# Attention scores and maxima with two heads side by side in TensorE's rows, and the offsets as small products of their own

## The chip, the cores and the metric

One core of a Trainium2 chip runs the whole program. Its engines run their own queues of instructions in order and wait for each other on semaphores: TensorE (products into PSUM), VectorE, ScalarE, GpSimd and SyncE, which here only issues DMA transfers. The metric is the device time of one execution in microseconds (us); lower is better.

## What is computed

The input is 8 blocks of 512 tokens with 256 features. Four residual layers follow each other: an attention with 16 heads of 16 features, causal, with a slope per head added to the scores (ALiBi); a mixture of 32 experts of which each token takes 6; a second attention, whose scores are multiplied by a decay over the distance; and the same mixture again. Each is preceded by a layer norm.

```python
# first attention, per block
q, k, v = proj(q_w), proj(k_w), proj(v_w)               # 16 heads x 16
scores = einsum('bhid,bhjd->bhij', q, k) / sqrt(16)
scores = where(causal, scores - distance * slope[head], -inf)
out = einsum('bhij,bhjd->bhid', softmax(scores), v) @ o_w
# second attention
scores = einsum('bhqd,bhkd->bhqk', qh, k_rec) / sqrt(256)
attn = softmax(scores * exp(-0.01 * abs(t[:, None] - t[None, :])))
```

## The kernel before

The program runs two stages, each an attention (function `attention`) with the routing of its mixture inside, then the experts of that mixture, and at the end the last sums. `attention` is called once with `decayed` false (tiles named `_a`) and once true (`_b`). It works in 8 rounds, one for each block of 512 tokens; a round has 4 groups of 4 heads, and a group has ND steps: 4 in the first attention (one for each block of 128 keys), 8 in the second, which takes keys after and before the query as two forms (`forms`), with different factors.

**Precision and stacks.** The q and k values are split into a high and a low half (`hi`, `lo`), stored to DRAM by SyncE (`store_halves`) and loaded back by it (`load_stack`) as stacks: rows are (half, feature), 64 rows for the four combinations, and columns are 4 heads of 512 tokens. Above the 64 rows a stack of `qst` and `kst` holds rows of offsets: in the first attention the slopes (`alibi`), ones, and the row maxima of the scores, in the second decay factors (`krow`) and the maxima. Rows between are zero, filled at the start by ScalarE (L971) and VectorE (L1371). So one product of 98 rows (first) or 104 rows (second) gives the scores less their maximum.

**A step.** TensorE's order in one step (`round_`, L917) is:

1. `scores`: for two pairs of heads, two products (L761) into the two banks of `sbank[pair]`, one head to a bank, then two masks (L764) onto the diagonal block. ScalarE takes the exponential (L1015) and frees the pair's bank (`p_ready`).
2. `pass1`: products of q and k (L741) of the group two ahead, 96 rows, for its maxima. 16 tiles a group, so 4 a step in the first attention and 2 in the second. Tile i has head i // 4 and query block i % 4; in the first attention it has (block + 1) x 128 columns, so a step has 128, 256, 384 and 512; in the second always 512. VectorE reduces each tile to row maxima (L1157), in the same order.
3. Once a group, `transpose_max` (L747) turns the maxima; they are split, stored to DRAM and loaded into the stack rows by SyncE (`load_max`, L515 and L520). The next group's first scores wait for that load (`m_in`).
4. The stages that `stages` lists for this step: projections for the next block (q, k, v; L720, L729), the output of the last one (oT, onT, y), its routing (rxT, rlog, rup, rrank, rdown).
5. `weigh` (L780): the weighted sums of the step before, four heads in four column tiles of 32, two passes each.

The products of 2, 3 and 4 take their PSUM banks from a ring of three, in an order written out by `plan_round`; `Ring.take` makes TensorE wait until the bank's last holder is read. For an L741 tile that is VectorE's maximum of the tile that had the bank before.

SyncE's queue is in order too. In a round it runs `load_max`, the stores of the next block's halves, and `load_stack` for the next groups, each behind the wait of the one ahead.

At the start, before round 0, `pass1` runs for two whole groups with only one `transpose_max` between.

Of the kernel before, what the change touches and what calls it, by code (L numbers as in the profile page):

```python
# [104 lines left out]
def attention(nc, sem, decayed, ident, identb, maskb, w_dram, tab, qk_dram, m_dram, x_dram, stacks, w_exp,  # L105
# [30 lines left out]
    ROWS = 104 if decayed else 98  # L136
# [6 lines left out]
    NMI = forms  # L143
# [99 lines left out]
    with ExitStack() as ctx:  # L243
# [24 lines left out]
        zero = sb("zero", [P, 1])  # L268
# [61 lines left out]
        fill_set = s("fill_set")  # L330
        q_filled = s("q_filled")
        k_filled = s("k_filled")
# [90 lines left out]
        TABS = 16 * G * (1 if decayed else 3)  # L423
# [12 lines left out]
        def _(sp):  # L436
# [27 lines left out]
            for g in range(G):  # L464
                if decayed:
                    sp.dma_start(kst[g][96:ROWS, :, :].bitcast(F32),
                                 tab["krow"].unsqueeze(1).broadcast_to([ROWS - 96, HG, L])).then_inc(tabs, 16)
                else:
                    if g == 0:

                        sp.wait_ge(q_filled, G)
                        sp.wait_ge(k_filled, 1)
                        sp.wait_ge(rows_out, 16 * len(tab["scratch"]))
                    sp.dma_start(kst[g][64:66, :, :].bitcast(F32),
                                 tab["alibi"][:, HG * g:HG * g + HG, :]).then_inc(tabs, 16)

                    for stack, row in ((qst[0][g], 64), (kst[g], 96)):
                        sp.dma_start(stack[row:row + 2, :, :].bitcast(F32),
                                     tab["ones"].unsqueeze(1).broadcast_to([2, HG, L])).then_inc(tabs, 16)
# [13 lines left out]
            def load_stack(n, r):  # L493
# [5 lines left out]
                heads = slice(HG * g, HG * g + HG)  # L499
# [196 lines left out]
        def _(pe):  # L696
# [214 lines left out]
            for i in range(HG * TB):  # L911
                pass1(ring_start, -1, 4, i)
# [935 lines left out]
```

## Time and profile before

| | us |
|---|---|
| median of 3 runs | 3004.35 |
| lowest, highest | 2991.01, 3014.0 |
| the profiled execution | 3009.85 |
| its span, first to last instruction | 3008.2 |
| first attention, rounds | 75 to 823 |
| first experts | 918 to 1271 |
| second attention, rounds | 1391 to 2468 |
| second experts | 2558 to 2925 |
| last sums | 2925 to 3008 |
| TensorE busy, share of the span | 2388.0, 79% |
| VectorE busy | 1615.6, 54% |
| ScalarE busy | 1202.9, 40% |
| GpSimd busy | 927.8, 31% |

The profile is that of one execution. PE is TensorE's product, PEld its weight load (they overlap), DVE VectorE, ACT ScalarE, POOL GpSimd, SPq SyncE's queue of DMA issues. A product's end is modelled, so products in a row overlap a little in the records; the distance from start to start is the better measure. PEclk is the clock granted to TensorE, as a share of 2.4 GHz; a slice at 0.5 ran at 1.2 GHz. An idle time is put down to what ended it.

### The profile page before, as it was taken

How to read it: one execution, taken by the hardware profiler on the slowest of the kernel's cores; microseconds unless marked ns; L12 is line 12 of the kernel's file. 1: busy time of each engine (PE TensorE's matmuls, PEld its weight loads, DVE VectorE, ACT ScalarE, POOL GpSimd, SP SyncE). 2: the span in 40 equal slices, each digit the busy share in tenths (PEclk: the TensorE clock that was granted, in tenths of full speed). 3: DMA queues.
4: the chain of work that ended last, by engine and by line, in shares of the span. 5: the costliest groups of instructions: out<-in, count | busy, mean ns of one | idle time of the engine just before them, and what ended most of it. 6: DMA issues, size and time to landing. Idle time of an engine off the chain costs nothing. (4 is left out here: it accounts for less than half of the span.)

```text
span 3008.2 us, 54323 instructions
## 1 busy us (share of the span) xinstructions
PE 2388.0 (79%) x15044; PEld 1628.4 (54%) x15045; DVE 1615.6 (54%) x5714; ACT 1202.9 (40%) x2439; POOL 927.8 (31%) x985
## 2 busy tenths in 40 slices
PE   4998888899837999827659888888789972899980
PEld 2555454455517999813324445444445541899970
DVE  4665555566524666535335555555456632566657
ACT  2333223233305666622324444343345530566650
POOL 0003303321444666610011314040403333466650
PEclk7998879889858999956869899897889996999995
DMA  5435424533485666575546556464646337666659
GB/s 152 109 91 152 129 70 135 150 104 98 134 282 181 192 187 188 163 195 117 111 88 125 159 118 177 98 180 87 171 90 175 113 132 243 223 192 187 191 165 371
DMA packets 294495, 467.98 MB, mean 156 GB/s; under 512 B 36168, under 2 KB 196056, under 8 KB 294312
## 3 DMA queue, kind: packets, MB, share of 16 engines
q1 hardware_dynamic: 226976, 314.42, 38.1%
q0 software_dynamic: 63120, 147.38, 16.9%
q10 hardware_dynamic: 4224, 4.19, 0.4%
q8 instruction: 67, 1.10, 0.2%
q14 instruction: 108, 0.88, 0.1%
HBM read 263.23 MB, written 202.72 MB: 155 GB/s over the span
## 5 line engine op out<-in xcount | busy, mean ns | idle before, releaser
L1015 ACT ACTIVATE pt_b<-s_b,sfac_b 128x512 f32<-128x512 f32 (+3 forms) x512 | 381.4, 791 | 431.8 <-PE s_b L764 428.8
L1537 POOL DMA_INDIRECT ys<-ey,eplace x448 | 432.3, 965 | 323.1 <-issue 186.9
L1157 DVE CUSTOM_DVE_ANT_0 r_b<-r_b,dwin_b 128x512 f32<-128x512 f32 x512 | 343.2, 716 | 277.5 <-PE r_b L741 267.1
L1568 PEld LDWEIGHTS ebg<-exT,ewup 128*128 128x128 f32 x3584 | 472.5, 193 | 31.6 <-DVE ewup L1639 6.7
L1568 PE MATMUL ebg<-exT,ewup 128*128 128x128 f32 x3584 | 477.3, 276 | 3.2 <-DVE ehT L1646 3.0
L1639 DVE COPY ewup<-w_exp 128x512 f32 x448 | 191.8, 428 | 322.7 <-PE ebg L1568 229.7
L761 PE MATMUL s_b<-stacks 104*128 104x128 f32 (+3 forms) x1024 | 295.5, 384 | 41.2 <-DMA stacks<-m 26.6
L741 PE MATMUL r_b<-stacks 96*128 96x512 f32 x512 | 209.7, 490 | 134.0 <-DVE mcol_b L1157 73.2
L1157 DVE CUSTOM_DVE_ANT_0 r_a<-r_a,cwin_a 128x128 f32<-128x128 f32 (+3 forms) x512 | 240.2, 515 | 129.4 <-PE r_a L741 110.5
L1015 ACT ACTIVATE pt_a<-s_a 128x1024 f32<-128x1024 f32 (+3 forms) x256 | 170.6, 702 | 282.5 <-PE s_a L764 281.7
L761 PEld LDWEIGHTS s_b<-stacks 104*128 104x128 f32 x1024 | 166.2, 204 | 196.2 <-issue 134.5
L1576 PE MATMUL eby<-w_exp,ehT 128*128 x896 | 268.6, 382 | 1.1 <-ACT ey L1613 1.1
L741 PE MATMUL r_a<-stacks 96*128 96x128 f32 (+3 forms) x512 | 173.0, 424 | 93.9 <-DVE mcol_a L1157 51.8
L1613 ACT ACTIVATE ey<-eby,ext 128x256 f32<-128x256 f32 x448 | 212.3, 474 | 83.6 <-PE eby L1576 74.8
L1559 PE MATMUL ebx<-ident,ext 128*128 128x128 f32 x896 | 173.1, 275 | 72.6 <-DMA ext<-xs 72.6
L656 POOL DMA_INDIRECT xs<-xr_b,idx_b x192 | 188.1, 979 | 135.3 <-DVE idx_b L1289 70.2
L656 POOL DMA_INDIRECT xs<-xr_a,idx_a x192 | 185.5, 966 | 131.1 <-issue 69.0
L780 PE MATMUL o_b<-pt_b,v_b 128*32 128x512 f32 (+3 forms) x2048 | 209.9, 484 | 1.4 <-ACT pt_b L1015 1.2
L1604 ACT COPY exT<-ebx 128x256 f32<-128x256 f32 x448 | 167.0, 373 | 72.5 <-PE ebx L1559 72.1
L1608 ACT ACTIVATE eth<-ebg 128x128 f32<-128x128 f32 x448 | 124.4, 278 | 147.8 <-PE ebg L1568 145.8
L741 PEld LDWEIGHTS r_b<-stacks 96*128 96x128 f32 x512 | 89.7, 212 | 153.0 <-DVE mcol_b L1157 87.6
L741 PEld LDWEIGHTS r_a<-stacks 96*128 96x128 f32 x512 | 93.4, 219 | 134.6 <-DVE mcol_a L1157 85.8
(292 smaller groups left out, 3426.0 us busy)
## 6 DMA issues: line engine op xcount, KB each, us to landing
stacks<-qk SPq DMA_DIRECT2D x320, 256.0 KB, 5.4
ext<-xs SPq DMA_DIRECT2D x448, 160.0 KB
w_exp<-ys SPq DMA_DIRECT2D x8, 3072.0 KB
xl_b<-ys POOLq DMA_DIRECT2D x42, 512.0 KB, 10.3
w_exp<-in_gu SPq DMA_DIRECT2D x4, 4096.0 KB, 27.4
qk<-hi_b SPq DMA_DIRECT2D x64, 256.0 KB
qk<-hi_a SPq DMA_DIRECT2D x48, 256.0 KB
qk<-lo_b SPq DMA_DIRECT2D x48, 256.0 KB
```

What stands on the lines that cost most here:

```text
L656: nc.gpsimd.indirect_dma_start(xs_dram, bass.IndirectOffsetOnAxis(ap=idx[:, i, k:k + 1], axis=0), xr[:, i, :], None).then_inc(sent, 16)
L741: nc.tensor.matmul(bank[:, 0:cols], qst[0][g][0:96, h, qb * P:(qb + 1) * P], kst[g][0:96, h, 0:cols], start=True, stop=True).then_inc(p1_m ...
L761: nc.tensor.matmul(sbank[pair][:, hh, q0:q1], kst[g][:, h, kb * P:(kb + 1) * P], qst[f][g][:, h, q0:q1], start=True, stop=False)
L780: mm = nc.tensor.matmul(obank[32 * h:32 * h + 32, q0:q1], v[:, kb, at:at + 32], pt[d % 2][h // 2][:, h % 2, q0:q1], start=d == 0, stop=d = ...
L1015: nc.scalar.activation(pt[d % 2][pair][:, :, q0:q1], sbank[pair][:, :, q0:q1], ACT.Exp, scale=sfac[:, f, kb:kb + 1] if decayed else 1.0).t ...
L1157: nc.vector.tensor_tensor_reduce(out=bank[:, 0:cols], in0=bank[:, 0:cols], in1=other, scale=1.0, scalar=LOW, op0=ALU.mult if decayed else ...
L1537: nc.gpsimd.indirect_dma_start(ys_dram, bass.IndirectOffsetOnAxis(ap=at, axis=0), y[q % NB][:], None).then_inc(y_out[q % NB], 16)
L1559: mm = nc.tensor.transpose(bx[q % 2][:, c, :], xt[q % NX][:, c * P:(c + 1) * P], ident[:])
L1568: mm = nc.tensor.matmul(bg[q % 2][:, half, :], wup[q % 2][:, (2 * c + half) * FI:(2 * c + half + 1) * FI], xT[q % 2][:, c, :], start=c == ...
L1576: nc.tensor.matmul(by[q % 2][:, :], hT[q % NH][:], w_exp[:, bass.ds(w + DC * 2 * FI, D)], start=True, stop=True).then_inc(y_mm, 1)
L1613: nc.scalar.activation(y[q % NB][:], by[q % 2][:], ACT.Copy, scale=xt[q % NX][:, bass.ds(column, 1)]).then_inc(y_ready, 1)
L1639: nc.vector.tensor_copy(wup[q % 2][:], w_exp[:, bass.ds(w, DC * 2 * FI)]).then_inc(wup_ready, 1)
```

## The change

Stacks get a new form: two heads side by side in the rows (0 to 63 and 64 to 127) and two in the columns, so a stack is half as wide. The offsets leave them: `qrow` (for each group) and `krow` (for each form) hold only the offset rows, once from row 0 and once from row 64. The zero rows and the fills that made them are gone, and the waits on those fills.

- A score pair is now four products: offsets of the low head (4 rows in the second attention, 18 in the first), product of the high head (64 rows), product of the low head, offsets of the high head. Each head's two add up in its own bank. The masks stay.
- A pair of maxima tiles is made together, one head of the low rows and one of the high: two products of 64 rows in the second attention; four in the first, with slopes of 16 rows. Both banks are taken before the first product.
- The order of tiles is now head pair, query block, side: in the first attention a step has 128, 128, 256, 256 columns and the next 384, 384, 512, 512.
- `load_stack` issues twice as many transfers of half the size; `load_max` two (NMI) in both attentions, each for one side.

```diff
-    ROWS = 104 if decayed else 98
+    NB = 4 if decayed else 18
-    NMI = forms
+    NMI = 2
         def stack(i):
-            return stacks[0:ROWS, i * HG * L:(i + 1) * HG * L].rearrange("p (h l) -> p h l", h=HG)
+            return stacks[:, i * 2 * L:(i + 1) * 2 * L].rearrange("p (h l) -> p h l", h=2)
+        qrow = [stack((forms + 1) * G + g) for g in range(G)]
+        krow = [stack((forms + 2) * G)[:, f, :] for f in range(forms)]
...
                 wait_alone(sp, pv_done, ND * (G * n + r - G + 1))
-                for d in range(2):
-                    for f in range(forms):
-                        sp.dma_start(qst[f][g][32 * d:32 * d + 32, :, :].bitcast(F32),
-                                     qk_rows(f, n_)[heads, 0:2].rearrange("h r d t -> (r d) h t")
+                for par in range(2):
+                    heads = slice(HG * g + par, HG * g + HG, 2)
+                    for d in range(2):
+                        at = 64 * par + 32 * d
+                        for f in range(forms):
+                            sp.dma_start(qst[f][g][at:at + 32, :, :].bitcast(F32),
+                                         qk_rows(f, n_)[heads, 0:2].rearrange("h r d t -> (r d) h t")
+                                         ).then_inc(st_ready[g], 16)
...
-                for f in range(forms):
-                    row = 96 + 4 * f
-                    sp.dma_start(qst[f][g][row:row + 2 * forms, :, :].bitcast(F32),
-                                 m_rows.rearrange("(h q) r t -> r h q t", q=TB)).then_inc(m_in, 16)
+                for par in range(2):
+                    row = 64 * par + NB - 2 * forms
+                    sp.dma_start(qrow[g][row:row + 2 * forms, :, :].bitcast(F32),
+                                 m_rows.rearrange("(p c) r t -> p r c t", p=2)[par]).then_inc(m_in, 16)
...
+            def halves(par):
+
+                return slice(64 * par, 64 * par + 64)
+
             def pass1(ring, n, r, i):
 
-                g, h, qb = r % G, i // TB, i % TB
+                g, h, qb = r % G, i // (2 * TB), i // 2 % TB
...
-                bank = ring.take(pe, ("p1", r, i), (p1_max, HG * TB * (G * n + r) + i + 1))
+                banks = [ring.take(pe, ("p1", r, i + par), (p1_max, HG * TB * (G * n + r) + i + par + 1))
+                         for par in range(2)]
                 cols = L if decayed else (qb + 1) * P
-                nc.tensor.matmul(bank[:, 0:cols], qst[0][g][0:96, h, qb * P:(qb + 1) * P],
-                                 kst[g][0:96, h, 0:cols], start=True, stop=True).then_inc(p1_mm, 1)
+                at = slice(qb * P, (qb + 1) * P)
+
+                def product(par, **order):
+                    return nc.tensor.matmul(banks[par][:, 0:cols], qst[0][g][halves(par), h, at],
+                                            kst[g][halves(par), h, 0:cols], **order)
+
+                def slopes(par, **order):
+                    rows = slice(64 * par, 64 * par + H)
+                    return nc.tensor.matmul(banks[par][:, 0:cols], qrow[g][rows, h, at], krow[0][rows, 0:cols], **order)
+
+                if decayed:
+                    for par in range(2):
+                        product(par, start=True, stop=True).then_inc(p1_mm, 1)
+                else:
+                    slopes(0, start=True, stop=False)
+                    product(1, start=True, stop=False)
+                    product(0, start=False, stop=True).then_inc(p1_mm, 1)
+                    slopes(1, start=False, stop=True).then_inc(p1_mm, 1)
...
-                    for hh in range(2):
-                        h = 2 * pair + hh
-                        nc.tensor.matmul(sbank[pair][:, hh, q0:q1], kst[g][:, h, kb * P:(kb + 1) * P],
-                                         qst[f][g][:, h, q0:q1], start=True, stop=False)
+                    def product(par, **order):
+                        nc.tensor.matmul(sbank[pair][:, par, q0:q1], kst[g][halves(par), pair, kb * P:(kb + 1) * P],
+                                         qst[f][g][halves(par), pair, q0:q1], stop=False, **order)
+
+                    def offsets(par, **order):
+                        rows = slice(64 * par, 64 * par + NB)
+                        nc.tensor.matmul(sbank[pair][:, par, q0:q1], krow[f][rows, kb * P:(kb + 1) * P],
+                                         qrow[g][rows, pair, q0:q1], stop=False, **order)
+
+                    offsets(0, start=True)
+                    product(1, start=True)
+                    product(0, start=False)
+                    offsets(1, start=False)
...
-            for g in range(G):
-                for f in range(forms):
-                    nc.scalar.copy(qst[f][g][64:ROWS, :, :].rearrange("p h t -> p (h t)"),
-                                   zero[64:ROWS, :].broadcast_to([ROWS - 64, HG * L])).then_inc(q_filled, 1)
...
-                h, qb = i // TB, i % TB
+                h, qb = i % 2 * 2 + i // (2 * TB), i // 2 % TB
...
-            nc.vector.memset(zero[:], 0.0).then_inc(fill_set, 1)
-            for g in range(G):
-                ms = nc.vector.memset(kst[g][64:96, :, :].bitcast(F32), 0.0)
-            ms.then_inc(k_filled, 1)
```

## Rows read from the trace of the kernel before

**Rows 1.** Windows: us, busy us by engine (count), PEclk, DMA share, GB/s.

```profile
75.00:823.00 748.00, 660.23 (x3635) 388.38 (x3633) 430.66 (x1691) 232.59 (x384) 172.71 (x195) 0.88 0.42 116
1391.00:2468.00 1077.00, 902.55 (x5687) 497.99 (x5686) 568.12 (x1786) 448.04 (x656) 233.32 (x243) 0.88 0.52 124
```

**Rows 2.** Timeline, TensorE, second attention: start us, length us, instructions merged, idle before.

```profile
1920.80 0.70 PE L741 MATMUL r_b<-stacks 96*128 96x512 f32 x2
1921.43 0.64 PE L780 MATMUL o_b<-pt_b,v_b 128*32 128x256 f32 x8
1922.00 0.44 PE L761 MATMUL s_b<-stacks 104*128 104x128 f32 x2
1922.28 0.29 PE L764 MATMUL s_b<-maskb,identb 128*128 128x128 bf16 x2
...
1926.82 0.85 PE L780 MATMUL o_b<-pt_b,v_b 128*32 128x384 f32 x8
1927.60 0.73 PE L761 MATMUL s_b<-stacks 104*128 104x512 f32 x2
1928.18 0.29 PE L764 MATMUL s_b<-maskb,identb 128*128 128x128 bf16 x2
...
1931.35 0.71 PE L741 MATMUL r_b<-stacks 96*128 96x512 f32 x2
1931.89 0.27 PE L747 MATMUL r_b<-ident,mpost_b 128*16 128x128 f32 x1
```

**Rows 3.** Timeline, TensorE, before the first round.

```profile
26.98 3.62 PE L729 MATMUL r_a<-wv_a,xT_a 128*128 128x256 f32 x16
...
32.05 1.99 PE L905 MATMUL s_a<-pt_a 64*128 64x256 f32 x8 [0.46 <-ACT pt_a L1060]
```

**Rows 4.** Timeline, one step of the first attention: maxima on VectorE, loads on TensorE.

```profile
150.25 0.41 PEld L741 LDWEIGHTS r_a<-stacks 96*128 96x128 f32 x3
...
150.73 0.30 DVE L1157 CUSTOM_DVE_ANT_0 r_a<-r_a,cwin_a 128x128 f32<-128x128 f32 x1 [0.82 <-PE r_a L741]
150.95 0.14 DVE L1157 DVE_READ_ACCUMULATOR2_ANT mcol_a<- 128x1 f32 x1
...
151.14 0.19 PEld L741 LDWEIGHTS r_a<-stacks 96*128 96x128 f32 x1 [0.47 <-DVE mcol_a L1157]
...
151.33 0.60 DVE L1157 CUSTOM_DVE_ANT_0 r_a<-r_a,cwin_a 128x384 f32<-128x384 f32 x1
...
151.84 0.73 DVE L1157 CUSTOM_DVE_ANT_0 r_a<-r_a,cwin_a 128x512 f32<-128x512 f32 x1
```

**Rows 5.** Waits: who waited for whom, us in total, times, longest us.

```profile
PEld r_a L741 <- DVE mcol_a L1157: 85.8, 119, 3.8
PEld s_b L761 <- ACT pt_b L1015: 52.4, 79, 6.3
...
PE r_a L741 <- DMA stacks<-qk: 35.6, 6, 13.0
```

**Rows 6.** Timeline, SyncE's stack loads and TensorE's wait, group 2 of a round.

```profile
2178.41 0.81 SPq L503 DMA_DIRECT2D stacks<-qk  x2
...
2180.91 0.50 SPq L506 DMA_DIRECT2D stacks<-qk  x1
...
2189.70 1.21 PE L741 MATMUL r_b<-stacks 96*128 96x512 f32 x2 [6.51 <-DMA stacks<-qk]
```

**Rows 7.** Timeline, VectorE at the start of both stages: the fourth filling, what follows.

```profile
7.88 1.76 DVE L1371 MEMSET stacks<- 32x2048 f32 x1 [0.38 <-issue]
...
10.02 1.40 DVE L1102 BATCH_NORM_STATS2 stats_a<-xl_a 128x6 f32<-128x256 f32 x4
...
1294.09 5.01 DVE L1385 TENSOR_TENSOR xl_b<-pt_b,xl_b 128x1024 f32<-128x1024 f32 x4 [5.93 <-DMA xa_b<-ys]
```

**Rows 8.** Timeline, VectorE's maxima before the second attention's first round.

```profile
1365.50 0.73 DVE L1157 CUSTOM_DVE_ANT_0 r_b<-r_b,dwin_b 128x512 f32<-128x512 f32 x1
...
1366.15 0.73 DVE L1157 CUSTOM_DVE_ANT_0 r_b<-r_b,dwin_b 128x512 f32<-128x512 f32 x1
```

More of the change, by code:

```diff
@@ L422, in attention @@
         LOADED = 16 * (4 + len(tables))
-        TABS = 16 * G * (1 if decayed else 3)
+        TABS = 16 * 2 * (forms if decayed else 1 + G)
         def x_rows(dram, n):
@@ L462, in _ @@
                 sp.dma_start(t_[:], tab[name]).then_inc(r_in, 16)
-            for g in range(G):
+            if not decayed:
+                sp.wait_ge(rows_out, 16 * len(tab["scratch"]))
+            for par in range(2):
                 if decayed:
-                    sp.dma_start(kst[g][96:ROWS, :, :].bitcast(F32),
-                                 tab["krow"].unsqueeze(1).broadcast_to([ROWS - 96, HG, L])).then_inc(tabs, 16)
-                else:
[L469 to L479, printed above, removed]
+                    for f in range(forms):
+                        sp.dma_start(krow[f][64 * par:64 * par + NB, :].bitcast(F32),
+                                     tab["krow"][f]).then_inc(tabs, 16)
+                else:
+                    sp.dma_start(krow[0][64 * par:64 * par + NB, :].bitcast(F32), tab["alibi"][par]).then_inc(tabs, 16)
+                    for g in range(G):
+                        sp.dma_start(qrow[g][64 * par:64 * par + H, :, :].bitcast(F32),
+                                     tab["own"][:, 2 * g:2 * g + 2, :]).then_inc(tabs, 16)
             def qk_rows(f, n):
@@ L907, in _ @@
                     mm.then_inc(kv_mm, 1)
-            pe.wait_ge(q_filled, G * forms)
-            pe.wait_ge(k_filled, 1)
             pe.wait_ge(tabs, TABS)
-            for i in range(HG * TB):
+            for i in range(0, HG * TB, 2):
                 pass1(ring_start, -1, 4, i)
             transpose_max(ring_start, -1, 4)
-            for i in range(HG * TB):
+            for i in range(0, HG * TB, 2):
                 pass1(ring_start, -1, 5, i)
@@ L930, in round_ @@
                                 pe.wait_ge(radded, 2 * (n - 1))
-                        for r, i in tiles(g, d, last):
+                        for r, i in tiles(g, d, last)[::2]:
                             pass1(ring, n, r, i)
@@ L1367, in stage @@
                     shared_add(ring, n - 1)
-            nc.vector.memset(zero[:], 0.0).then_inc(fill_set, 1)
-            for g in range(G):
-                ms = nc.vector.memset(kst[g][64:96, :, :].bitcast(F32), 0.0)
-            ms.then_inc(k_filled, 1)
             if begin:
@@ L1746, in hybrid_kernel @@
         kv_dram = [dram(f"kv{i}", [D, D]) for i in range(2)]
-        scratch = {n: dram(n, ins[n].shape) for n in ("krow", "alibi", "ones")}
+        scratch = {n: dram(n, ins[n].shape) for n in ("krow", "alibi", "own")}
         xs_dram = dram("xs", [XROWS, XW])
@@ L1792, in constants @@
     slope = (2.0 ** (-8.0 / H)) ** (np.arange(H) + 1)
-    t = {"ident": np.eye(P), "alibi": np.stack(split12(slope[:, None] * (j[None, :] - mid)))}
-    t["krow"], t["ones"] = np.zeros((8, L)), np.ones((2, L))
+    t = {"ident": np.eye(P), "alibi": np.ones((2, H + 2, L)), "own": np.zeros((H, H // 2, L))}
+    for h, parts in enumerate(zip(*split12(slope[:, None] * (j[None, :] - mid)))):
+        t["alibi"][h % 2, h // 2 * 2:h // 2 * 2 + 2] = parts
+        t["own"][h // 2 * 2:h // 2 * 2 + 2, h // 2] = 1.0
+    t["krow"] = np.zeros((2, 4, L))
     for f, sign in ((0, -1.0), (1, 1.0)):
         high, low = split12(np.exp(sign * LDECAY * (j - mid)))
-        t["krow"][4 * f:4 * f + 4] = [high, low, low, high]
+        t["krow"][f] = [high, low, low, high]
     t["cwin"] = np.zeros((P, L))
```

15 lines of the change are left out of this document (5 added, 10 removed).

## The prediction

> **What bounds the kernel now.** I read the windows by stage first [rows 1]. TensorE works 660 of the 748 us of the first attention's rounds and 903 of the 1077 us of the second's: both are its queue, run in order, so each term below asks what TensorE's queue does. The expert stages and the last sums (918 to 1271 and 2558 to 3008 us) are not touched. Then I read the timeline of TensorE in packed steps [rows 2] and at the start [rows 3], one step of the first attention with VectorE beside it [rows 4], the waits [rows 5], and three places where another queue decides [rows 6 to 8]. In [rows 2] the reader sees steps of the second attention without idle time: two score groups (L761, then its masks, L764), two products for maxima (L741), a weighing (L780). In [rows 4] he sees a step of the first attention that does stop: the load of the fourth L741 product waits for the first maximum.
>
> **What a product costs.** Two score products of 128 columns last 0.28 us until the masks start, two of 512 columns 0.58 us [rows 2]: 0.30 us for 768 columns, 0.39 ns a column, and 0.18 us fixed, mostly the first weight load. Rows of the operand do not count: eight products over 64 rows take 1.99 us, sixteen over 128 rows 3.62 us, 0.25 and 0.23 us each for 256 columns [rows 3]. So the cut from 104 or 98 rows to 64 saves nothing by itself; what it can give is that two products in different rows run at once. The trace of before has no such pair. It has the same thing in columns: L780 gives each of four heads 32 columns, and its eight passes of 384 columns take 0.78 us (1926.82 to 1927.60), where one after the other, at 0.23 us for 256 columns, they would take 2.8 us. That is nearly four at a time. I take it that halves of the rows do the same; the other end, no overlap, is a rival. The Trainium skill, "TensorE: Matmul & The Clock Gate", Part 3: Packing small matmuls, says that products in different row groups run concurrently, 3.07 times faster for four tiles of 32 rows; no run here shows it for rows. By it the scores' term below is 0 and rival 2 falls away.
>
> **Scores.** 768 groups of two products (two a step: 8 steps, 4 groups and 8 rounds in the second attention, 512; 4 steps in the first, 256) become four: offsets low, product high, product low, offsets high. With overlap that is two streams again: 0. Without it, two more streams of 320 columns on average, 0.25 us a group, 192 us. A gain here is bounded by the load inside the 0.18 us, and is a rival too.
>
> **Maxima of the second attention.** Two L741 products of 512 columns take 0.54 us before an untiled successor (1931.35 to 1931.89); overlapped, 0.20 us less. 30 groups of 8 pairs lie in the rounds: 240 x 0.20 = 48 us, 55 at the 0.88 clock of [rows 1]. Not all arrives. TensorE's score loads already wait 52 us for ScalarE [rows 5], which a shorter pair lengthens; and before group 2 of a round TensorE waits for offsets and stacks (6.51 us in [rows 6]), so time saved in the group ahead falls into that wait. Ends 0 and -55; I take half: **-27 us**.
>
> **Maxima of the first attention.** Here each pair is four products, slopes and product crosswise: no stream less. But two edits change the waits. First, a pair takes both banks before it issues anything, and there are three: the next pair needs the bank of this pair's first tile, so its maximum, where a tile used to need that of three tiles back. Second, the order changes from 128, 256, 384, 512 columns in each step to 128, 128, 256, 256 and 384, 384, 512, 512 in turn. From [rows 4]: load of the first tile to the start of its maximum 0.48 us; 128 columns of maximum 0.22 us, 384 0.51 (151.33 to 151.84), and 512 0.65 [rows 8]; accumulator read 0.14; release 0.05. Before: fourth load 0.89 us after the first, then 0.11 + 0.20 of load and stream: 1.20 us. After, small step: 0.48 + 0.05 for the second stream + 0.22 + 0.14 + 0.05 = 0.94, then 0.11 + 0.20: 1.25. Large step: 0.48 + 0.25 + 0.51 + 0.14 + 0.05 = 1.43, then 0.11 + 0.40: 1.94. Mean 1.60, so 0.40 more a step; seven full rounds and half of the last are 120 steps: **+48 us**. The nearest row is the present wait there, 86 us on the loads [rows 5]; ends 20 and 65. Queued behind is all that TensorE does next, scores included. Stages that take the second pair's bank in a large step wait as well: that maximum ends about 3.0 us after the first load, and TensorE is there after 1.94 plus some 0.5 us of the stage's first bank. q, onT, rxT, rup and rdown meet it, some 2.5 us a round, seven rounds: **+18 us** (0 to 30). Against that, five rounds already wait for stacks (35.6 us less the 13.0 of the start [rows 5]); six of the lengthened steps lie between the projections that start that chain and its end, 2.4 us a round: **-12 us** (0 to -20).
>
> **Start of both stages.** The filling with zeros goes. In the first stage VectorE's fourth filling ends at 9.64 us and the statistics start at 10.02 [rows 7]; the inputs must land too, so of the 8 us I take **-3 us** (0 to -8). In the second VectorE afterwards waits 5.93 us for gathered rows [rows 7], so the fill is covered: 0; without that cover it would be 8 us. The first 32 tiles of each stage have nothing between them. In the second VectorE runs them 0.65 us apart [rows 8]; in pairs, a product of 0.6 us at the lower clock (2189.70, two in 1.21 us) and the release stand between, some 0.3 us more a pair. 32 pairs, part of it hidden by the load of the first offsets: **+7 us** (0 to 13).
>
> **DMA issues.** Stack loads double in number at half the size: 6 to 12 a group, 4 to 8 in the first attention. SyncE spends 0.4 to 0.5 us on each [rows 6], 2.6 us more a group. What hides it: the sixth is issued by 2181.4 and the product that waits for it starts at 2189.7, so landing sets the end, and the bytes are the same. Behind them on SyncE is the next load of offsets, needed a group later. **+3 us** (0 to 36, if 2.6 us showed in each of 14 rounds). The offsets' loads become two of half the size in the second attention, two for one in the first: 0.4 us of issue a group, in the same 36.
>
> Sum: -27 + 48 + 18 - 12 - 3 + 7 + 3 = +34 us on the profiled execution of 3009.85 us, whose span is 3008.2. That execution is 5.5 us over the median of 3004.35 us, so the median goes to about 3040 us (+1.2%). With the terms towards their ends but not all at once, 2990 to 3085.
>
> **Rival 1: a change of tile height empties TensorE.** L741 takes 0.63 us when L780 follows (1920.80 to 1921.43) and 0.54 when L747 follows [rows 2]: entering the column tiles costs 0.09 us, and after it a weight load is exposed. A score group would then have four changes (full to 32 rows, 64, 32, full) in place of at most one, with offsets and products one after the other: 4 x 0.09, three loads of 0.1, one more stream of 0.12, less 0.15 that is paid today: 0.63 us, x 768 = 484 us. The first attention's maxima, 240 pairs at about 0.6 us: 144; the second's lose 0.2 each: 48. With the +34: 710 us, **3715 us**. For it: those 0.09 us. Against it: L747, 16 columns wide, follows L741 without any of it, so a narrower product alone does not empty the array, and nothing in the trace changes the height. The Trainium skill, "TensorEngine Tiling (Array Packing)", Tiling Modes, says that changing the tiling mode, not just the tile, drains TensorE; by it this rival would be the forecast. The trace agrees for columns, at 0.09 us a change; no run here shows it for rows.
>
> **Rival 2: no overlap between the halves,** or of the weight loads only. Streams add up: 192 us in the scores, 60 in the first attention's maxima, and the 27 us of gain go: 34 + 279 = 313, some **3318 us**; with loads alone one after the other about half, 3180. For it: no two products in different rows stand in the trace. Against it: the columns.
>
> **Rival 3, on the other side: the first load of a score group is hidden.** With four products in two halves, the next group's first load, into rows that the last product doesn't use, could run ahead. Price 0.1 us x 768 = 77 us: **2965 us**; from 45% of that hidden the change is no loss. Against it: the masks (L764) stand between, use all rows and take only 0.1 us.
>
> **Chances.** Forecast 0.53, rival 1 0.19, rival 2 0.16, rival 3 0.12. The range 2950 to 3335 us takes in the forecast and rivals 2 and 3 and leaves out rival 1. The forecast's own range is 2990 to 3085. One per cent, about what a measurement of this kernel can tell from no change, ends at 2974 and 3034: faster 0.10 (most of rival 3), same 0.28 (under half of the forecast, the rest of rival 3), slower 0.62.
>
> **What would show it.** Right: the two products of a pair of maxima start some ns apart in the second attention, whose steps are 0.2 us shorter; in the first attention a wait for VectorE's maxima inside every step, longest where columns are 384, its total over 130 us. Rival 1: about 0.1 us between offsets and product and between product and mask, and a second attention of over 1350 us. Rival 2: four score products spread evenly. Rival 3: score groups shorter than 0.28 and 0.58 us before the masks. I am wrong in the mechanism if the first attention isn't longer, and in the size if its pairs' wait is hidden by stages that were waiting anyway.

## The result and the profile after

The changed kernel takes 4271.97 us (median of four, 4258.18 to 4286.56) beside 3007.99 us for the kernel before: 1.422 times as long (interval 1.414 to 1.430). The prediction was 3040 us, with a range up to 3335. Its first rival, named at 3715 us, has the mechanism, and the time lies beyond that too.

The windows by stage of the changed kernel, first attention's rounds and second's, with the columns of [rows 1]:

```profile
75.00:1404.00 1329.00, 1281.88 (x4640) 650.43 (x4640) 468.85 (x1726) 245.27 (x387) 175.46 (x198) 0.65 0.23 65
1968.00:3715.00 1747.00, 1670.22 (x6693) 784.58 (x6693) 572.75 (x1784) 476.77 (x656) 233.24 (x242) 0.62 0.31 76
```

748 us became 1329 and 1077 became 1747. By its records TensorE works nearly all of it (1282 and 1670 us), so the loss is not waiting. And the granted clock is 0.65 and 0.62, where it was 0.88: in most of each stage it stands at 1.2 GHz.

What TensorE does with its time shows in its timeline in the second attention (start us, length us, line, operation, tile, count). The columns are those of [rows 2]:

```profile
2014.35 0.50 PE L782 MATMUL s_b<-stacks 4*128 4x512 f32 x1
2014.77 0.50 PE L777 MATMUL s_b<-stacks 64*128 64x512 f32 x2
2015.21 0.50 PE L782 MATMUL s_b<-stacks 4*128 4x512 f32 x1
2015.64 0.29 PE L790 MATMUL s_b<-maskb,identb 128*128 128x128 bf16 x2
2015.85 0.50 PE L745 MATMUL r_b<-stacks 64*128 64x512 f32 x2
2016.29 0.64 PE L806 MATMUL o_b<-pt_b,v_b 128*32 128x128 f32 x8
2016.86 0.79 PE L782 MATMUL s_b<-stacks 4*128 4x512 f32 x1
2017.58 0.80 PE L777 MATMUL s_b<-stacks 64*128 64x512 f32 x2
2018.31 0.79 PE L782 MATMUL s_b<-stacks 4*128 4x512 f32 x1
2019.03 0.39 PE L790 MATMUL s_b<-maskb,identb 128*128 128x128 bf16 x2
2019.35 0.79 PE L782 MATMUL s_b<-stacks 4*128 4x512 f32 x1
```

A score group of 512 columns goes from offsets (4 rows, L782) to the pair of products (64 rows, L777), back to offsets and on to the masks (128 rows, L790). At 2.4 GHz it takes 1.50 us (2014.35 to 2015.85); the group of the same shape in [rows 2] takes some 0.68 us (0.58 to its masks, and about 0.10 for them). From one height to the next it takes 0.42 to 0.44 us. The next step falls to 1.2 GHz, and the same group takes 2.49 us (2016.86 to 2019.35). The pair itself does what the change wanted: two products of 512 columns (L777 x2, L745 x2) are done in the time of one; in the trace the second starts 3 ns after the first.

The span grew by 1248 us, the time from the first matmul to the last by 1251. This can be split by summing, over all matmuls of both traces, the distance from one start to the next (a wait counts to the instruction ahead of it). The last column is the share of that time whose matmul started at 1.2 GHz:

| instructions | before, us | after, us | difference | share at 1.2 GHz, before and after |
|---|---|---|---|---|
| scores and masks | 489 | 1340 | +851 | 0.21, 0.70 |
| maxima | 491 | 614 | +123 | 0.24, 0.76 |
| weighing, not changed | 327 | 390 | +63 | 0.18, 0.69 |
| all others, not changed | 1598 | 1812 | +215 | 0.17, 0.44 |

Two thirds are in the scores. The last two rows hold the same instructions in both kernels: 278 us that they take longer, with the share at the lower clock. With the mean time of each of their forms at either clock, that share comes to some 320 us, an estimate; their waits got some 50 us shorter.

### The profile page after: what moved, and what is told of

Its sections match the earlier page's. It is cut to its first block and busy times, and to the rows that moved or that the text cites. A ratio compares the mean times of both kernels' runs of the same rounds, so it can differ in the third digit from the quotient of the medians.

```text
span 4256.5 us, 59262 instructions
## 1 busy us (share of the span) xinstructions
PE 3786.3 (89%) x17092; PEld 2180.4 (51%) x17093; DVE 1640.6 (39%) x5704; ACT 1220.0 (29%) x2427; POOL 926.5 (22%) x985
## 5 line engine op out<-in xcount | busy, mean ns | idle before, releaser
L1033 ACT ACTIVATE pt_b<-s_b,sfac_b 128x512 f32<-128x512 f32 (+3 forms) x512 | 406.8, 794 | 1010.4 <-PE s_b L790 1010.1
L782 PE MATMUL s_b<-stacks 4*128 4x128 f32 (+3 forms) x1024 | 554.0, 541 | 6.2 <-issue 6.2
L782 PEld LDWEIGHTS s_b<-stacks 4*128 4x128 f32 x1024 | 249.3, 243 | 372.1 <-issue 306.1
L750 PE MATMUL r_a<-stacks 16*128 16x128 f32 (+3 forms) x512 | 287.6, 562 | 54.5 <-DVE mcol_a L1175 42.2
L777 PE MATMUL s_b<-stacks 64*128 64x128 f32 (+3 forms) x1024 | 278.4, 541 | 0.0
L806 PE MATMUL o_b<-pt_b,v_b 128*32 128x512 f32 (+3 forms) x2048 | 273.6, 618 | 0.8 <-ACT pt_b L1033 0.8
L782 PE MATMUL s_a<-stacks 18*128 18x256 f32 (+3 forms) x512 | 268.2, 524 | 0.0
L745 PE MATMUL r_b<-stacks 64*128 64x512 f32 x512 | 182.5, 709 | 88.5 <-DVE mcol_b L1175 61.9
L750 PEld LDWEIGHTS r_a<-stacks 16*128 16x128 f32 x512 | 127.4, 249 | 169.7 <-issue 105.8
L782 PEld LDWEIGHTS s_a<-stacks 18*128 18x128 f32 x512 | 120.1, 235 | 177.2 <-issue 158.7
```

The lines of the kernel that those rows point to most:

```text
L750: return nc.tensor.matmul(banks[par][:, 0:cols], qrow[g][rows, h, at], krow[0][rows, 0:cols], **order)
L777: nc.tensor.matmul(sbank[pair][:, par, q0:q1], kst[g][halves(par), pair, kb * P:(kb + 1) * P], qst[f][g][halves(par), pair, q0:q1], stop=F ...
L782: nc.tensor.matmul(sbank[pair][:, par, q0:q1], krow[f][rows, kb * P:(kb + 1) * P], qrow[g][rows, pair, q0:q1], stop=False, **order)
L806: mm = nc.tensor.matmul(obank[32 * h:32 * h + 32, q0:q1], v[:, kb, at:at + 32], pt[d % 2][h // 2][:, h % 2, q0:q1], start=d == 0, stop=d = ...
L1033: nc.scalar.activation(pt[d % 2][pair][:, :, q0:q1], sbank[pair][:, :, q0:q1], ACT.Exp, scale=sfac[:, f, kb:kb + 1] if decayed else 1.0).t ...
```

## The experiments

Three theories stood at the start. Theory 1: each change of tile height costs TensorE a fixed time. Theory 2: the few rows of the small products are what costs, through the clock. Theory 3: the pairs' waits for banks make the loss. The edits are shown shortened, with lines joined. The windows shown below run from the first weighing to the last of each attention, first attention first. With that cut the kernel before and the changed one read:

```profile
85.00:811.00 726.00, 642.10 (x3581) 376.55 (x3580) 422.97 (x1675) 228.62 (x378) 163.62 (x185) 0.89 0.42 115
1400.00:2457.00 1057.00, 891.95 (x5642) 489.36 (x5642) 559.22 (x1760) 445.57 (x650) 223.68 (x232) 0.89 0.52 124
```

```profile
105.00:1394.00 1289.00, 1251.17 (x4559) 634.16 (x4557) 453.58 (x1676) 239.04 (x378) 166.41 (x188) 0.65 0.23 65
1979.00:3708.00 1729.00, 1661.36 (x6660) 778.15 (x6658) 564.16 (x1760) 474.03 (x650) 226.63 (x235) 0.62 0.31 76
```

**Products grouped by height.**

```diff
-offsets(0, start=True); product(1, start=True); product(0, start=False); offsets(1, start=False)
+offsets(0, start=True); offsets(1, start=True); product(0, start=False); product(1, start=False)
```

The slopes and products of the first attention's maxima are grouped in the same way.

> The changed kernel with one edit: in every score group both offset products come first, then both 64-row products, then the masks (before the edit: offset, product, product, offset), and in the first attention's maxima both slope products come ahead of both 64-row products. The work is the same; a score group goes through three changes of tile height instead of four. Theory 1 (each change of height empties TensorE and shows the weight load, about 0.2 us at 2.4 GHz and 0.3 us at 1.2 GHz beside the columns of one product): a group of 256 columns falls from 1.15 to about 0.83 us at the full clock and from 1.84 to about 1.33 us at half, the kernel by 250 to 390 us plus some 80 us of the maxima, to about 3,800 to 3,950 us. Theory 2 (small products are dear in themselves, by their few rows): the same small products run, so the time stays within 60 us of 4,270. Theory 3 (the pairs' waits for banks make the loss): within 60 us of 4,270 too.

Measured: 3659.48 us (one execution). Windows:

```profile
102.00:1196.00 1094.00, 994.32 (x4559) 501.07 (x4557) 432.12 (x1676) 238.80 (x378) 164.59 (x187) 0.68 0.27 76
1783.00:3109.00 1326.00, 1217.21 (x6658) 576.24 (x6658) 562.72 (x1761) 469.12 (x650) 225.93 (x234) 0.75 0.40 99
```

Timeline of a group of 512 columns at 2.4 GHz:

```profile
2007.59 0.50 PE L782 MATMUL s_b<-stacks 4*128 4x512 f32 x2
2008.03 0.50 PE L777 MATMUL s_b<-stacks 64*128 64x512 f32 x2
2008.45 0.29 PE L790 MATMUL s_b<-maskb,identb 128*128 128x128 bf16 x2
2008.67 0.50 PE L782 MATMUL s_b<-stacks 4*128 4x512 f32 x2
```

The same products, small ones among them, in another order: 613 us less. The group takes 1.08 us. The two offsets now run at once like the two products, so a group loses a pass over its columns as well as a change; the table below tells the two apart. Theories 2 and 3, which asked for 4,270, fall as accounts of the main loss. It came out below the 3,800 of theory 1; the clock of the second attention rose to 0.75 as well, which that sum had left out.

**Offsets of 64 rows, and of 32.** Rows of zeros are added behind the 4 or 18, so that the sums stay; order as in the changed kernel.

```diff
-rows = slice(64 * par, 64 * par + NB)
+rows = slice(64 * par, 64 * par + 64)      # the other run: 64 * par + 32
```

With 64 rows the slopes get 64 too.

> The changed kernel with the offsets' and slopes' products given 64 rows, the rows behind the first 4 or 18 being zeros, in the changed kernel's order. The sums are the same. Offsets and products then have one height, and a score group goes through two changes of height instead of four (into the 64-row products and out to the masks of 128 rows). Theory 1: the group of 256 columns costs the two pairs' 0.107 us each, two changes of 0.2 us and the masks, about 0.6 us at the full clock instead of 1.15, so 768 groups give back 420 us at the full clock and about 690 at half; with the maxima 3,350 to 3,750 us. Theory 2 (few rows are what lowers the clock): a similar direction, since rows are filled too; the run with 32 rows tells the two apart. Theory 3 (bank waits): within 60 us of 4,270.

> The changed kernel with the scores' offsets given 32 rows instead of 4 or 18, the added rows being zeros; order and changes of height are as in the changed kernel, and the sums are the same. Theory 1 (changes of height): nothing moves, 4,230 to 4,310 us, and the granted clock of the second attention stays at 0.62. Theory 2 (the few rows of the small products lower the clock): the granted clock rises towards the 0.88 of the kernel before and the time falls by several hundred us, to about 3,700.

Measured: 3198.01 us with 64 rows and 4231.81 us with 32 (one execution each). Windows of the one with 64 rows:

```profile
95.00:925.00 830.00, 700.74 (x4557) 381.22 (x4556) 430.90 (x1675) 234.63 (x378) 163.88 (x186) 0.90 0.35 101
1513.00:2645.00 1132.00, 986.26 (x6658) 483.00 (x6656) 562.20 (x1761) 456.91 (x650) 222.28 (x232) 0.85 0.47 115
```

Timeline of a group of 512 columns in it:

```profile
1924.17 0.49 PE L786 MATMUL s_b<-stacks 64*128 64x512 f32 x1
1924.18 0.72 PE L781 MATMUL s_b<-stacks 64*128 64x512 f32 x2
1924.51 0.39 PE L786 MATMUL s_b<-stacks 64*128 64x512 f32 x1
1924.84 0.28 PE L794 MATMUL s_b<-maskb,identb 128*128 128x128 bf16 x2
1925.06 0.50 PE L786 MATMUL s_b<-stacks 64*128 64x512 f32 x1
```

Windows of the one with 32 rows:

```profile
105.00:1387.00 1282.00, 1238.82 (x4559) 629.01 (x4557) 453.47 (x1677) 238.83 (x378) 167.08 (x189) 0.66 0.23 65
1974.00:3682.00 1708.00, 1635.53 (x6658) 768.21 (x6656) 564.29 (x1760) 473.32 (x650) 226.45 (x235) 0.63 0.31 77
```

One height for offsets and products takes 1074 us off the changed kernel, more than theory 1 asked for, again with a higher clock (0.90 and 0.85). Offsets (L786) and products (L781) now follow each other with 0.01 us between two halves, and the group takes 0.89 us. Up to eight times the rows in a small product, with the height still different, moves the time by one per cent and the clock by 0.01: theory 2 falls. (A kernel with the masks in two halves of 64 rows as well, and one with the weighing in halves, weren't tried, so a kernel without any change of height in its step is left open.)

**Products alone.** Offsets and slopes left out, so scores and maxima lack them.

```diff
-offsets(0, start=True); product(1, start=True); product(0, start=False); offsets(1, start=False)
+product(0, start=True); product(1, start=True)
```

> The changed kernel with the offsets' and slopes' products left out, so that scores and maxima lack offsets and slopes; the two 64-row products, the masks and everything else stay. A score group has two changes of height (masks to products and back) and half the columns of the kernel before. Theory 1: a 256-column group takes 0.107 us, two changes of 0.2 us and the masks, about 0.49 us at 2.4 GHz against 0.42 to 0.45 before: 3,050 to 3,350 us, by how far the clock falls. Theory 2 (the small products lower the clock): the granted clock comes back to 0.88 and the kernel, with fewer columns than before, comes in under 2,950. Theory 3 (pairs of banks): the first attention's maxima still wait for pairs, so the first attention stays well above its 748 us by those waits while the second falls below its 1,077.

Measured: 3130.70 us (one execution).

```profile
86.00:915.00 829.00, 692.81 (x3582) 356.55 (x3580) 432.31 (x1677) 232.54 (x378) 163.78 (x186) 0.79 0.36 101
1501.00:2577.00 1076.00, 912.94 (x5644) 425.49 (x5643) 561.50 (x1760) 451.79 (x651) 222.99 (x232) 0.84 0.49 121
```

With the offsets left out altogether and half the columns in the scores, the kernel is still slower than before: the two remaining changes of height eat what the pair saves. A group of 512 columns takes 0.651 us beside 0.671 before, one of 128 columns 0.475 beside 0.375. Most of the loss stands in the first attention, 829 us beside 726, where the pairs' waits come on top (38 us by themselves, see pairs of tiles below). The clock (0.79 and 0.84) stays under 0.89 without any small product.

**Two changes of height put into the kernel before.** Second attention only; the stationary rows are zeros.

```diff
 nc.tensor.matmul(sbank[pair][:, hh, q0:q1], kst[g][:, h, ...], qst[f][g][:, h, q0:q1], start=True, stop=False)
+if decayed and hh == 0:
+    nc.tensor.matmul(sbank[pair][:, hh, q0:q0 + P], kst[g][64:96, h, ...], qst[f][g][64:96, h, q0:q0 + P], ...)
```

> The kernel before with one edit: in every score group of the second attention (512 groups) a product of 32 rows and 128 columns stands between the two heads' products; its stationary rows are zeros, so the sums stay. It brings two changes of tile height into a group that had none, with next to no columns of its own (0.053 us at 2.4 GHz). Theory 1 (price of a change of height as read in the traces of the changed kernel and of its variants: start to start is the columns plus 0.20 us where the height changes, the columns plus about 0.10 us where it stays): the group gets longer by 0.10 us at the change into it and 0.25 us for the small product, 0.35 us at the full clock and about 0.55 us at half, 512 times 180 to 280 us: 3,175 to 3,280 us, and the granted clock of the second attention falls below its 0.88. Rival (the height costs nothing, what counted in the changed kernel was the number of columns): 512 times 0.053 us, 27 us, about 3,025 us, clock as before.

Measured: 3207.79 us (one execution). The second attention's window:

```profile
1404.00:2653.00 1249.00, 1145.27 (x6150) 642.15 (x6150) 560.32 (x1760) 469.21 (x650) 222.44 (x232) 0.87 0.44 105
```

Timeline of a group of 512 columns:

```profile
1928.65 0.50 PE L761 MATMUL s_b<-stacks 104*128 104x512 f32 x1
1929.08 0.32 PE L764 MATMUL s_b<-stacks 32*128 32x128 f32 x1
1929.33 0.49 PE L761 MATMUL s_b<-stacks 104*128 104x512 f32 x1
1929.67 0.29 PE L767 MATMUL s_b<-maskb,identb 128*128 128x128 bf16 x2
1929.76 0.48 PE L761 MATMUL s_b<-stacks 104*128 104x512 f32 x1
```

About 200 us for 512 small products, 0.40 us each, in the otherwise untouched kernel. The expected fall of the clock hardly came (0.87 beside 0.89). The group takes 1.11 us, and the column count explains 0.05 of the 0.44 that it is longer. A small product of full height was not run beside it; but in the kernel before the second product of a group of 128 columns takes 0.12 us until its masks, so the two changes of height have most of the 0.44.

**The table of prices.** These are medians over all groups of 512 columns in each trace, from the first product's start to the start of what follows the masks. A pass is one product, or one pair that runs at once, over 512 columns.

| kernel | changes of height | passes | us at 2.4 GHz | us at 1.2 GHz |
|---|---|---|---|---|
| before | 0 | 2 | 0.671 | 1.214 |
| products alone | 2 | 1 | 0.651 | 1.053 |
| offsets of 64 rows | 2 | 2 | 0.881 | 1.480 |
| grouped | 3 | 2 | 1.080 | 1.773 |
| changed kernel | 4 | 3 | 1.502 | 2.491 |
| before and a 32-row product of 128 columns | 2 | 2 and a quarter | 1.114 | too few |

A pass more at the same height is 0.881 - 0.651 = 0.23 us. A change is 1.080 - 0.881 = 0.20 us; 1.502 - 1.080 - 0.23 = 0.19; and (1.114 - 0.671 - 0.05) / 2 = 0.20. At 1.2 GHz a pass is 1.480 - 1.053 = 0.43 us, and a change 1.773 - 1.480 = 0.29 and 2.491 - 1.773 - 0.43 = 0.29.

The first two changes cost the split kernels less: with two passes, 0.21 us lies between 0 changes and 2. The distances from start to start (medians, 512 columns, 2.4 GHz) show why. A change has two parts of about 0.10 us each beside the 0.23 us of a pass: one in the first product behind it, one at the step to the other height. A product between two changes has both, 0.43 us in the changed kernel. With one product run twice there (the last run of those on the clock), it is 0.33 us from the first pass to the second and 0.32 from the second to the offsets; with 64 rows everywhere likewise 0.33 and 0.33. In the kernel before the first product behind the masks has its part without a change: 0.335 us to the second product, 0.238 from there to the masks. So next to masks a change adds only its step: 0.09 us going in (0.326 in place of 0.238) and 0.12 coming out (0.149 in place of 0.028).

**Pairs of tiles and two banks at once, in the kernel before.**

```diff
-bank = ring.take(pe, ("p1", r, i), ...)
+banks = [ring.take(pe, ("p1", r, i + par), ...) for par in range(2)]
```

The heads go in pairs on TensorE and VectorE; products stay whole.

> The kernel before with the changed kernel's order of the maxima and nothing else of it: tiles go in pairs of heads, and two banks are taken at once ahead of both products. All products stay whole (98 and 104 rows) and no height changes. The prediction's step: pairs wait longer for VectorE's maxima, +48 us, and the stages' second banks +18 us, so about 3,060 to 3,075 us, all of it in the first attention's and the second's maxima. Rival: the waits move about but TensorE's total stays, within 15 us of the kernel before.

Measured: 3050.53 us (3040.51 to 3061.50), 1.0162 times before (1.0127 to 1.0198). Windows:

```profile
88.00:852.00 764.00, 630.22 (x3582) 372.22 (x3580) 430.77 (x1675) 229.07 (x378) 163.32 (x185) 0.89 0.40 109
1441.00:2495.00 1054.00, 885.57 (x5644) 486.91 (x5642) 561.47 (x1761) 445.86 (x651) 223.53 (x232) 0.89 0.51 124
```

Waits of the first attention's maxima, products and loads, for VectorE (us in total, times, longest):

```profile
PE r_a L744 <- DVE mcol_a L1160: 109.3, 134, 3.8
PEld r_a L744 <- DVE mcol_a L1160: 102.0, 91, 4.0
```

The products' wait in the kernel before, then loads' and products' in the changed kernel:

```profile
PE r_a L741 <- DVE mcol_a L1157: 51.8, 85, 3.6
PEld r_a L750 <- DVE mcol_a L1175: 50.4, 91, 0.8
PE r_a L750 <- DVE mcol_a L1175: 42.2, 134, 0.6
```

46 us by the medians, under the 3,060 that was expected. Between the two profiled executions it is 38 us, which is the growth of the first attention's window; 3 us more ahead of it are offset by 3 less in the second's. The loads' wait for VectorE rose from the 85.8 us of [rows 5] to 102.0, the products' from 51.8 to 109.3. The pair step of the prediction was real, and smaller than stated. In the changed kernel it is partly buried: there the same two waits are 50.4 (loads) and 42.2 us, since the slower products leave VectorE time.

**What the clock follows.** Two kernels add columns at unchanged changes of height: the grouped variant with its products first and each pair run twice, and the changed kernel with one 64-row product run twice, first results overwritten. The control of the first is the same variant with each pair run once.

```diff
-offsets(0, start=True); offsets(1, start=True); product(0, start=False); product(1, start=False)
+product(0, start=True); product(1, start=True)      # this line once: the control; twice: pairs twice
+offsets(0, start=False); offsets(1, start=False)
...
-product(1, start=True)      # the changed kernel; next line: one product twice
+product(1, start=True, stop=True); product(1, start=True, stop=False)
```

> The control for the run with the pairs twice: the grouped variant with the products ahead of the offsets, each pair run once. Same work and three changes of height a group. If the place of the offsets plays no part: within 50 us of the grouped variant's 3,659 us, granted clock of the second attention near 0.75, against 3,635 us and 0.86 with the pairs twice. Rival (the order by itself lifted the clock, not the added columns): clock near 0.86 and, without the added columns' 187 us, about 3,400 to 3,500 us.

> The grouped variant (offsets together, products together) with the products ahead of the offsets and each pair of 64-row products run twice, the first result overwritten; the sums stay. A score group has three changes of height as in the grouped variant, but TensorE streams columns for a larger share of the time. Theory A (the granted clock follows the share of time in which the array streams, not the count of changes): the clock of the second attention rises from 0.75 towards 0.88, and the kernel is no slower than the grouped variant's 3,659 us in spite of 1,536 products more, about 3,590 to 3,680 us. Theory B (the clock follows the changes of height themselves): the clock stays near 0.75 and the added pairs cost their columns plus some 0.11 us at the full and 0.17 us at the half clock, 187 to 332 us in 768 groups: 3,850 to 3,990 us.

> The changed kernel with its four changes of height a group kept, and the upper half's 64-row product run twice in a row, the first result overwritten; the sums stay. 768 products are added. Theory A (the granted clock follows the share of time in which the array streams): the clock of the second attention rises from 0.62 to about 0.70, and the kernel is no slower than the changed kernel, 4,150 to 4,290 us. Theory B (it follows the changes of height): clock 0.62 and an added stream of columns plus 0.01 us in each of 768 groups, most of them at 1.2 GHz: about 170 us more, 4,400 to 4,480 us.

Measured: the control 3635.56 us (3611.75 to 3648.44; 1.211 times before, 1.203 to 1.218), pairs twice 3634.88 us (one execution), the changed kernel with one product twice 4445.11 us (4432.81 to 4465.65; 1.480 times before, 1.471 to 1.490). Windows of the three, in this order (control, pairs twice, changed kernel with one product twice):

```profile
102.00:1185.00 1083.00, 983.90 (x4557) 499.17 (x4556) 432.03 (x1675) 238.89 (x378) 164.47 (x187) 0.69 0.27 77
1772.00:3060.00 1288.00, 1178.73 (x6658) 565.83 (x6656) 562.61 (x1761) 467.88 (x650) 225.28 (x235) 0.78 0.41 101
```

```profile
105.00:1224.00 1119.00, 1021.60 (x5061) 527.76 (x5060) 432.10 (x1675) 238.88 (x378) 164.83 (x187) 0.71 0.26 75
1810.00:3080.00 1270.00, 1180.66 (x7675) 589.81 (x7674) 562.51 (x1760) 470.61 (x650) 223.94 (x233) 0.86 0.42 103
```

```profile
106.00:1470.00 1364.00, 1326.22 (x4810) 687.79 (x4808) 453.67 (x1677) 238.82 (x378) 165.97 (x188) 0.64 0.21 61
2057.00:3891.00 1834.00, 1767.49 (x7166) 868.06 (x7164) 564.44 (x1760) 473.32 (x650) 227.81 (x235) 0.63 0.29 71
```

With the pairs twice, TensorE runs 1,536 products more, and the kernel's one execution lies within the range of its control: the group of 512 columns takes 0.23 us more at 2.4 GHz (1.31 beside 1.08), but the second attention's clock goes from 0.78 to 0.86. In the changed kernel 768 products more cost 173 us and the clock does not move (0.63). So the clock follows neither the count of changes alone (0.78 and 0.86 at three) nor the added columns alone (0.62 and 0.63), and the run with 32 rows shows that added zero rows alone don't lift it. What it follows is left open.

**A faster kernel?** The kernel before with part of each step's maxima moved behind the weighing.

```diff
+for r, i in tiles(g, d, last)[-1:]:       # behind weigh(...), on TensorE and, in the same order, VectorE
+    pass1(ring, n, r, i)
```

> The kernel before with the last maxima tile of each step (the fourth of four in the first attention, the second of two in the second) issued behind the weighing instead of ahead of the stages, on TensorE and VectorE alike. Theory: TensorE waits there for VectorE to free a bank (rows of before: 86 us ahead of the loads of the first attention's maxima, 52 and 73 us ahead of the products of either attention's), and other products in between cover these waits: 30 to 120 us less, 2,880 to 2,975 us. Rival: VectorE's next maxima come later by as much, and the waits only move to the next step: within 15 us of the kernel before.

> The kernel before with the later half of each step's maxima tiles behind the weighing: the third and fourth of four in the first attention, the second of two in the second. The run with only the last tile moved took 20 us off the second attention and added 7 us to the first. Theory (waits for VectorE's banks are covered when the tiles stand in equal bunches): the first attention falls below its 726 us too, by up to half of the 86 us that its loads wait for VectorE: 2,940 to 2,975 us. Rival (the first attention's maxima are paced by VectorE's chain whatever their place): first attention within 10 us of before, about 2,985 us.

> The kernel before with only the second attention's second maxima tile of each step moved behind the weighing. Theory: the 20 us that the second attention lost in the run with both moved stay, the 7 us that the first attention gained go: 2,975 to 2,985 us. Rival: the two stages' differences were chance between executions: within 6 us of the kernel before.

Measured against before: the last tile of every step 2987.25 us, 0.9952 (0.9923 to 0.9981); the later half 2992.36 us, 0.9981 (0.9950 to 1.0012); the second attention alone 2997.87 us, 1.0005 (0.9972 to 1.0038). The first beats both kernels, by half a per cent: 17 us, where 30 was the least that was hoped. The other two can't be told from before; since the second attention alone gives nothing, where the 17 us come from is open. The waits for VectorE move on more than they go away: the first attention's maxima waited 85.8 (loads) and 51.8 us for it before and 86.8 and 45.0 in the first run.

## Why the prediction was wrong, step by step

**The forecast against rival 1.** The failed step is the scores' term, put at 0: four products were counted as two streams, with nothing for the changes of tile height between them. At 2.4 GHz these and the third pass make a group 0.73 us longer, 561 us in all; with the clock the scores lost 851 us. Rival 1 had this mechanism, with a chance of 0.19, and the range left it out. The argument against it was that nothing in the trace of before changes the height and that L747, 16 columns wide, follows L741 freely. That proves little. L747 keeps the tile's full height; it isn't a change of the kind in question. And the trace of before does hold products of 64 rows, L905 in [rows 3], but TensorE waits on both sides of them, 0.46 us ahead and 13.0 us behind [rows 5], so no row could show a price, and its absence was no evidence for none.

What the trace did hold is the change in columns. Its way out, not read in the prediction, bears out the 0.09 us of the way in: from the last weighing to the next score product, start to start, are 0.202, 0.309 and 0.416 us with 128, 256 and 384 columns, which is 0.107 us for every 128 columns and 0.095 beyond. With the load of 0.1 us behind it rival 1 priced a change at 0.19 us, where 0.20 was measured for heights. So its price was sound, and it had the better case.

The Trainium skill, "TensorEngine Tiling (Array Packing)", Key Properties, says that changing the tiling mode, not just the tile, drains TensorE. The runs agree for heights: 0.20 us a change at 2.4 GHz, 0.29 at 1.2. The prediction cited that rule and let the silence of the trace outweigh it.

**The size within rival 1.** It put 0.63 us on a score group, 484 us in all. By the medians of the groups at 2.4 GHz the difference is 0.61, 0.71, 0.77 and 0.83 us for 128 to 512 columns, mean 0.73, times 768: 561 us. The term was 14% low: a group of 512 columns takes 0.76 us beyond its columns (1.502 less three passes of 0.213 and 0.107 for the masks), where 4 x 0.09 and three loads of 0.1 were counted, 0.66.

**The term that no case had.** The 290 us left of the 851 in the scores, and the 278 us in instructions that the change doesn't touch, are by these estimates the clock: 0.88 before, 0.65 and 0.62 after. Every case of the prediction priced the attentions at the clock of [rows 1]. A rival that has TensorE stop at every change of height should have carried a second price at 1.2 GHz: a group of 512 columns takes 1.50 us at one level and 2.49 at the other. By that ratio, 1.66, the 676 us that rival 1 added become some 1,120 and its time some 4,160 us, an estimate, before the rest of the queue is slowed as well.

**Overlap of the halves, rival 2.** The forecast was right on the overlap: two products in different halves start 3 ns apart, as the prediction took from the columns. **Rival 3** went the other way: from the second mask to the next offsets it takes 0.149 us, where the kernel before went on to its next product after 0.028.

**Maxima of the second attention, -27 us.** A pair does save a pass, but it enters from the masks' height (0.149 against 0.028 us) and leaves to the weighing at 0.43 us: 0.58 against some 0.66 us for two products before, 0.08 us x 256, 21 us at the full clock, lost again to the lower one.

**Pairs in the first attention, +48 and +18, less 12.** For this sum of 54 us the experiment with whole products shows 38 us in the first attention's window: the right step, some 40% too dear. In the changed kernel the sign named for it, a total wait of over 130 us, did not come (50.4 and 42.2). **Start, +7 and -3.** The same experiment gives 3 us ahead of the first weighing, for the first attention alone. In the changed kernel the first maxima product starts 3.6 us earlier than before (43.5 beside 47.1 us), as the -3 said; but the first weighing starts 21 us later, its first 32 tiles having changes of height as well. **DMA issues, +3:** nothing in any run contradicts it, and nothing isolates it.

## What to carry to other kernels

Splitting a product so that parts run side by side pays only where everything around it has the same tile height: count the changes of height per step, at 0.1 to 0.2 us each here, before counting columns. Where a price is missing from a trace, ask whether any row could have shown it, and take the nearest change of the same kind as the price rather than nothing. And when a change makes TensorE stop more often, price the rest of its queue at the lower clock too, as the other end of the range.

## What the runs showed of the hardware beyond that

- A change of tile height between offsets and products (4, 18 or 32 rows and 64 or 104) cost 0.19 to 0.20 us at 2.4 GHz and 0.29 us at 1.2 GHz: about 0.10 us at the step and 0.10 in the first product behind it. The two changes between 64 rows and the masks cost 0.21 us together. Products of one height in two halves started 3 ns apart, and one more pair of the same height cost 0.23 us for 512 columns.
- 1,536 further products cost no time that four executions of the control could tell: 3634.88 us beside 3635.56, with the clock of the second attention at 0.86 in place of 0.78.
- A product of 4 rows took as long as one of 32: the groups of 512 columns measure 1.50 us in both kernels.
